# The down product of an expert tile in odd steps, three behind its up product, with two buffers for its input

## The chip, the cores and the metric

The kernel runs on one core of a Trainium2 chip. The metric is the device time of one execution in microseconds (us); the median of several runs is given. The profile and the trace are of one execution, taken by the hardware profiler.

## The reference

For one sequence of 2048 tokens of width 128 (16 heads of width 8) the reference computes a layer norm, and from it two branches whose results are multiplied:

```
xn = layernorm(x)
s  = causal attention(xn) with a relative position bias, softmax, output projection
g  = silu(mixture of 16 experts(xn)); top 2 of 16 per token, renormalized
     expert: h = silu(xf @ W1.T) * (xf @ W3.T);  y = h @ W2.T;  layernorm(y) * gm + bt
out = x + s * g
```

W1 and W3 have 256 rows, W2 has 128. The change is in the place of `y = h @ W2.T`.

## The kernel before

**Attention.** The heads are taken in 4 groups of 4. A group is 40 steps; step `at` is step `u = at % 40` of group `at // 40`, 160 steps in all. A step is one block of 128 keys against up to 512 queries (`STEPS`, line 69). In each step TensorE forms the scores of the four heads in two pairs (line 483, two matmuls for a pair), VectorE adds the bias where the block is near the diagonal (line 789, four instructions, one for a head), ScalarE takes the exponential pair by pair (line 652), and TensorE multiplies with the values one step later (line 470, "the value product" below). The scores of a pair have one buffer in PSUM: the scores of a step wait for the exponentials of the same pair of the step before. Blocks on the diagonal have only 384, 256 or 128 columns. These narrow blocks and the other biased ones lie mostly in even steps: u = 0, 2, 6, 8, 10, 14, 16, 18, 20, 22, 26, 28, 30, 32, 34 are biased, and u = 1, 3, 9, 11 of the odd ones; u = 10, 20, 32 (and 2) have 256 columns, u = 22, 34 (and 3, 11) 128, u = 18, 30 (and 1, 9) 384, the others 512.

**Experts.** The tokens are sorted by expert into 48 tiles of 128 rows. Tile `s` goes through the attention steps like this: the up product (`pe_up`, line 522, eight fp32 instructions) in step 30 + 2s; ScalarE's tanh on it (line 708) in the same step; VectorE's `dve_hidden` (lines 795 and 798), which makes the input `hidden` of the down product, in the next step; the down product (`pe_down`, line 532, four instructions) in step 32 + 2s, just ahead of the next tile's up product. Then the layer norm: `dve_centre` (lines 803, 805, 807) on VectorE in the step of the down product, the inverse root on GpSimd (lines 1165 and 1168), `dve_scale` (line 816) one step later, and in that step on the SP queue the store of the tile (line 1145) and the fetch of the weights of tile s + 4 (line 1100; there are four weight buffers). Every fourth tile, TensorE also turns four tiles of tokens (line 512) and ScalarE copies them (line 714).

**What sets the order.** Every engine's queue is written out by hand from tables of steps. TensorE's order in a step is: scores, then the extras of `pe_between` (a row-maximum window, line 432; the shift, line 441; a turn of a finished output, line 456; the down product; the up product; a turn of tokens), then the value product of the step before. VectorE's order in a step is: bias, `dve_hidden`, `dve_scale`, the copy of a finished output (line 764), the reduce of a window (line 734), the shift, the division of an output (lines 771 to 776), `dve_centre`. Windows stand at u = 17, 19, 21, 23, 25, 26, 29, 31, the shift at u = 33, copies of outputs at u = 0, 4, 12, 24, turns of outputs at u = 2, 6, 14, 26. The SP queue runs the same steps in order and also loads the operands of the next group at u = 1 to 8. GpSimd first makes the inverse roots of all tiles, then waits for the last store, then issues 32 indirect gathers (line 1307, eight for each of four token blocks) that bring the expert results back to token order; VectorE mixes a block (`dve_mix`, lines 825 and 829) in steps 134, 141, 145 and 149, after its eight gathers.

The tables that the change touches:

```
TILE_STEP = 30
TILE_EVERY = 2
UP_AT = {TILE_STEP + TILE_EVERY * s: s for s in range(LOOP_TILES)}
DOWN_AT = {u + TILE_EVERY: s for u, s in UP_AT.items()}
UP_LAST = max(DOWN_AT)
```

Of the kernel before, what the change touches and what calls it, by code (L numbers as in the profile page):

```python
# [15 lines left out]
P = 128  # L16
# [29 lines left out]
FF = 256  # L46
# [33 lines left out]
TILE_STEP = 30  # L80
TILE_EVERY = 2
UP_AT = {TILE_STEP + TILE_EVERY * s: s for s in range(LOOP_TILES)}
DOWN_AT = {u + TILE_EVERY: s for u, s in UP_AT.items()}
TURN_AT = {TILE_STEP + TILE_EVERY * (TB * m - 1): m for m in range(LOOP_TILES // TB)}
WINDOW_AT = {u: w for w, u in enumerate((17, 19, 21, 23, 25, 26, 29, 31))}
SHIFT_STEP = 33
# [10 lines left out]
START_STEP, SLOT_STEP, ROW_STEP, FETCH_STEP = 12, 13, 15, 17  # L97
UP_LAST = max(DOWN_AT)
LATE = (G - 1) * NS
# [45 lines left out]
def build(nc, x, w_t, bqk, rows, rel, router_t, experts, hot, mask, ident, tri, iota, partition, ones, head_of, out):  # L145
    ctx = ExitStack()

    def sb(name, shape, dt=F32):
        return ctx.enter_context(nc.sbuf_tensor(name, shape, dt))

    def sem(name):
        return ctx.enter_context(nc.semaphore(name))
# [6 lines left out]
    with ctx:  # L159
# [38 lines left out]
        is_safe = sb("is_safe", [P, T * H])  # L198
        o_sb = [sb(f"o_sb{b}", [P, CH]) for b in range(2)]
        bv_rows = o_sb[0][:, 0:P]  # L200
        l_rcp = sb("l_rcp", [P, QC, GH])
        part_max = sb("part_max", [P, GH, C])
        safe_sums = sb("safe_sums", [P, C])
# [5 lines left out]
        at = 0  # L209
# [16 lines left out]
        late = work[:, P_BUFS * GH * CH:]  # L226
# [6 lines left out]
        at = WB * WROW  # L233
# [3 lines left out]
        at += TB * P  # L237
        gate = late[:, at:at + FF]
        at += FF
        hidden = late[:, at:at + FF]  # L240
        at += FF
        slot_y = [late[:, at + b * D:at + (b + 1) * D] for b in range(YB)]
        chosen = [a[:, :].rearrange("p (t d) -> p t d", d=D) for a in (xnT, xn[:, :, :].rearrange("p t d -> p (t d)"))]
# [25 lines left out]
        up_ps = ps[:, 4, :]  # L269
        down_ps = ps[:, 5, 0:D]  # L270
# [90 lines left out]
        down_in_psum = sem("down_in_psum")  # L361
# [89 lines left out]
        def pe_out_turn(s, g, c, uses):  # L451

            nc.tensor.wait_ge(s["out_copied"], PRIME + g * C + ORDER.index(c) + 1)
            nc.tensor.wait_ge(s["misc_free"], PRIME + uses)
            for t in range(QC):
                last = nc.tensor.transpose(misc_ps[:, t * P:(t + 1) * P], o_sb[ORDER.index(c) % 2][:, t * P:(t + 1) * P],  # L456
                                           ident_sb[:, :])
            last.then_inc(s["misc_ready"], 1)
# [67 lines left out]
        def pe_down(s):  # L526

            nc.tensor.wait_ge(hidden_ready, s + 1)
            if s:
                nc.tensor.wait_ge(y_centred_ready, s)  # L530
            for f in range(FF // P):
                last = nc.tensor.matmul(down_ps, hidden[:, f * P:(f + 1) * P],  # L532
                                        expert_w[s % WB][:, 2 * FF + f * D:2 * FF + (f + 1) * D],
                                        start=(f == 0), stop=(f == FF // P - 1))
            last.then_inc(down_in_psum, 1)
# [23 lines left out]
        def pe_between(at):  # L559
# [27 lines left out]
            if at in OUT_TURN_AT:  # L587
                pe_out_turn(att, *OUT_TURN_AT[at], USE["out_turn", *OUT_TURN_AT[at]])
            if at in DOWN_AT:
                pe_down(DOWN_AT[at])  # L590
            if at in UP_AT:
# [201 lines left out]
        def dve_hidden(s, steps):  # L793
            nc.vector.wait_ge(gate_ready, s + 1)
            steps.did(nc.vector.scalar_tensor_tensor(out=gate, in0=gate, scalar=1.0, in1=up_ps[:, 0:FF],  # L795
                                                     op0=ALU.add, op1=ALU.mult))
            steps.wait()
            nc.vector.scalar_tensor_tensor(out=hidden, in0=gate, scalar=0.5, in1=up_ps[:, FF:2 * FF],  # L798
                                           op0=ALU.mult, op1=ALU.mult).then_inc(hidden_ready, 1)

        def dve_centre(s, steps):
            nc.vector.wait_ge(down_in_psum, s + 1)
            steps.did(nc.vector.bn_stats(y_st6[:, :], down_ps))  # L803
            steps.wait()
            nc.vector.bn_aggr(y_mv[:, s % 2, :], y_st6[:, :]).then_inc(y_stats_ready, 1)  # L805
            nc.vector.wait_ge(y_stats_ready, s + 1)
            nc.vector.scalar_tensor_tensor(out=y_centred[s % 2][:, :], in0=down_ps, scalar=y_mv[:, s % 2, 0:1],  # L807
                                           in1=expert_w[s % WB][:, 3 * FF:3 * FF + D], op0=ALU.subtract,
                                           op1=ALU.mult).then_inc(y_centred_ready, 1)

        def dve_scale(s):
            nc.vector.wait_ge(y_rstd_ready, 2 * (s + 1))
            nc.vector.wait_ge(y_centred_ready, s + 1)
            if s >= YB:
                nc.vector.wait_ge(slot_y_out[s % YB], 16 * (s // YB))
            nc.vector.scalar_tensor_tensor(out=slot_y[s % YB], in0=y_centred[s % 2][:, :],  # L816
                                           scalar=y_rstd[:, s % 2:s % 2 + 1],
                                           in1=expert_w[s % WB][:, 3 * FF + D:WROW], op0=ALU.mult,
                                           op1=ALU.add).then_inc(slot_y_ready, 1)
# [163 lines left out]
        def dve_safe(steps, c):  # L983
            sums = l_all[:, QC * c:QC * (c + 1), :].rearrange("p t h -> p (t h)")
            ok = is_safe[:, QC * H * c:QC * H * (c + 1)]
            steps.wait()
            steps.did(nc.vector.tensor_scalar(ok, sums, SAFE_SUM, None, ALU.is_le))
            steps.wait()
            steps.did(nc.vector.scalar_tensor_tensor(out=ok, in0=sums, scalar=1.0 / SAFE_SUM, in1=ok,
                                                     op0=ALU.is_ge, op1=ALU.mult))  # L990
            steps.wait()
            steps.did(nc.vector.tensor_reduce(safe_sums[:, c:c + 1], ok, AX.X, ALU.min))

        def dve_between(at, steps):

            g, u = divmod(at, NS)
            if at - 1 in UP_AT:
                dve_hidden(UP_AT[at - 1], steps)
            if at - 1 in DOWN_AT:
                dve_scale(DOWN_AT[at - 1])  # L1000
            if at in COPY_AT:
# [23 lines left out]
            if at in OUT_TURN_AT:  # L1025
                done, c = OUT_TURN_AT[at]
                dve_out_norm(att, steps, done * GH, c, USE["out_turn", done, c])
                if done == G - 1 and c != ORDER[-1]:
                    nc.vector.wait_ge(att["misc_free"], PRIME + USE["out_turn", done, c] + 1)
                    dve_safe(steps, c)  # L1030
            if at in DOWN_AT:
                dve_centre(DOWN_AT[at], steps)
# [512 lines left out]
```

## Time and profile before

| | us |
|---|---|
| median of 3 runs | 500.55 (499.75 to 500.56) |
| the profiled execution | 498.45 |
| its span, first to last instruction | 496.3 |
| TensorE busy, share of the span | 429.0 (86%) |
| ScalarE busy | 318.4 (64%) |
| VectorE busy | 287.9 (58%) |
| GpSimd busy | 115.7 (23%) |

A busy time is a union of instructions; matmuls are pipelined and their ends are modelled, so what a matmul costs is better read from the start of one to the start of the next. PE is TensorE's matmuls, PEld its weight loads, DVE is VectorE, ACT is ScalarE, POOL is GpSimd, SPq the SP queue. A bracket at the end of a row of the timeline is the idle time of the engine just before it and what ended it.

### The profile page before, as it was taken

The page shows a single profiled execution, that of the slowest core. Times are in us where ns is not written, and L with a number is a line of the kernel's source. Part 1 is how long each engine was busy: PE and PEld are TensorE (multiplying, and loading weights), DVE is VectorE, ACT ScalarE, POOL GpSimd, SP SyncE. Part 2 cuts the span into 40 slices and gives each one's busy share as a digit, 9 for nine tenths or more (in the row PEclk, how much of TensorE's full clock was granted, in tenths as well). Part 3 has the DMA queues.
Part 4 walks back from the last instruction along what each step waited for, and adds up shares of the span by engine and source line. Part 5 has one row for each costly group of instructions (what it writes and reads, how often), then busy time and mean ns, then how long its engine had stood idle before and what let it go on. Part 6 is the DMA issues. An engine that isn't in the chain of part 4 may idle for free.

```text
span 496.3 us, 8373 instructions
## 1 busy us (share of the span) xinstructions
PE 429.0 (86%) x2863; PEld 179.6 (36%) x2863; DVE 287.9 (58%) x955; ACT 318.4 (64%) x427; POOL 115.7 (23%) x191
## 2 busy tenths in 40 slices
PE   8479888986599899998999899998999898988981
PEld 3245332121144344443444345443444432121420
DVE  5734567544063766775673766776673665677522
ACT  1744566486267577776667577776667577988750
POOL 4210021777111111111111111111111116773000
PEclk9866797699599999999999999999999899999997
DMA  5340769731113387442433388442433101121010
GB/s 150 106 115 17 256 226 268 198 142 53 53 50 118 121 244 203 140 139 81 133 124 118 118 226 208 157 135 83 133 124 97 54 11 48 50 55 28 21 44 27
DMA packets 38468, 57.95 MB, mean 117 GB/s; under 512 B 5330, under 2 KB 28306, under 8 KB 38418
## 3 DMA queue, kind: packets, MB, share of 16 engines
q1 hardware_dynamic: 35088, 51.75, 34.5%
q0 software_dynamic: 2624, 5.40, 3.7%
q8 instruction: 25, 0.41, 0.3%
q10 hardware_dynamic: 708, 0.21, 0.2%
q14 instruction: 23, 0.19, 0.1%
HBM read 43.61 MB, written 13.66 MB: 115 GB/s over the span
## 4 chain that ended last, share of the span: by engine, by line
PE 52%; ACT 22%; DVE 12%; POOL 7%; issue 4%; DMA 1%; DVEq 0%; POOLq 0%; ACTq 0%
ACT work L652 20%; PE ps L483 15%; PE ps L470 14%; PE ps L522 9%; POOL slots_in L1297 6%; PE ps L532 4%; DVE ps L789 4%; PE ps L1324 2%; PE ps L1348 2%; PE ps L456 1%; DVE o_sb L764 1%; PE ps L547 1%; PE ps L512 1%; PE ps L555 1%; DVE row_max L734 1%
## 5 line engine op out<-in xcount | busy, mean ns | idle before, releaser
L652 ACT ACTIVATE work<-ps 128x1024 f32<-128x1024 f32 (+3 forms) x320 | 271.5, 895 | 123.7 <-DVE ps L789 70.0
L483 PE MATMUL ps<-aug 73*128 73x512 bf16 (+3 forms) x640 | 164.8, 363 | 26.6 <-ACT work L652 23.6
L470 PE MATMUL ps<-work,v_aug 128*9 128x512 f32 (+3 forms) x1280 | 152.8, 550 | 0.5 <-ACT work L652 0.4
L789 DVE TENSOR_TENSOR ps<-ps,bias_pm 128x256 f32<-128x256 f32 (+1 forms) x304 | 95.3, 377 | 51.2 <-PE ps L483 49.9
L483 PEld LDWEIGHTS ps<-aug 73*128 73x128 bf16 x640 | 43.6, 99 | 200.8 <-ACT work L652 156.3
L1165 POOL TENSOR_SCALAR y_eps<-y_mv 128x1 f32<-128x1 f32 x48 | 10.6, 222 | 235.9 <-DVE y_mv L805 235.9
L522 PE MATMUL ps<-work 128*128 128x128 f32 x384 | 51.6, 278 | 0.0
L522 PEld LDWEIGHTS ps<-work 128*128 128x128 f32 x384 | 47.6, 195 | 0.1
L1297 POOL DMA_INDIRECT slots_in<-xn,slot_i x32 | 31.1, 971 | 27.8 <-DVE slot_i L962 18.3
L734 DVE TENSOR_REDUCE row_max<-ps 128x8 f32<-128x512 f32 x32 | 22.1, 690 | 26.0 <-PE ps L432 25.8
L764 DVE COPY o_sb<-ps 128x512 f32<-128x512 f32 x16 | 11.1, 692 | 40.7 <-PE ps L470 40.7
L470 PEld LDWEIGHTS ps<-work,v_aug 128*9 128x9 f32 x1280 | 19.0, 89 | 41.8 <-issue 28.9
L532 PE MATMUL ps<-work 128*128 128x128 f32 x192 | 30.0, 279 | 0.0
L1168 POOL TENSOR_TENSOR y_rstd<-y_eps,neg_half 128x1 f32<-128x1 f32 x48 | 27.3, 568 | 8.8 <-POOL y_eps L1165 8.8
L532 PEld LDWEIGHTS ps<-work 128*128 128x128 f32 x192 | 27.3, 194 | 3.8 <-DVE work L798 1.0
L795 DVE SCALAR_TENSOR_TENSOR work<-work,ps 128x256 f32<-128x256 f32 x48 | 20.1, 418 | 12.5 <-ACT work L708 11.9
L803 DVE BATCH_NORM_STATS2 y_st<-ps 128x6 f32<-128x128 f32 x48 | 14.0, 292 | 19.9 <-PE ps L532 19.6
L708 ACT ACTIVATE work<-ps 128x256 f32<-128x256 f32 x48 | 18.6, 387 | 8.4 <-PE ps L522 7.5
L798 DVE SCALAR_TENSOR_TENSOR work<-work,ps 128x256 f32<-128x256 f32 x48 | 20.2, 421 | 1.6
L807 DVE SCALAR_TENSOR_TENSOR y_centred<-ps,y_mv,work 128x128 f32<-128x128 f32 x48 | 16.8, 351 | 1.7
L1307 POOL DMA_INDIRECT xnT<-slots_out,slot_i x16 | 15.9, 992 | 7.4 <-issue 4.6
L816 DVE SCALAR_TENSOR_TENSOR work<-y_centred,y_rstd,work 128x128 f32<-128x128 f32 x48 | 16.6, 346 | 1.1 <-POOL y_rstd L1168 0.8
(123 smaller groups left out, 277.8 us busy)
## 6 DMA issues: line engine op xcount, KB each, us to landing
work<-in_experts SPq DMA_DIRECT2D x48, 512.0 KB, 3.4
aug<-parts_dram SPq DMA_DIRECT2D x28, 288.0 KB
slots_in<-bias_pm SPq DMA_DIRECT2D x4, 768.0 KB, 9.5
work<-slots_in SPq DMA_DIRECT2D x12, 256.0 KB, 2.8
slots_out<-work SPq DMA_DIRECT2D x48, 64.0 KB, 1.5
parts_dram<-work SPq DMA_DIRECT2D x12, 192.0 KB, 5.0
bias_pm<-bias_dram SPq DMA_DIRECT2D x4, 512.0 KB, 7.2
aug<-parts_dram POOLq DMA_DIRECT2D x4, 288.0 KB, 4.1
```

The source lines that it names most:

```text
L470: last = nc.tensor.matmul(out_ps[h * COLS:h * COLS + VW, col:CH], v[:, j, h, :], prob[buf][:, h, 0:n], start=(u in FIRST_STEP), stop=(u in ...
L483: nc.tensor.matmul(pair_ps[pair][:, i, 0:n], aug[b][0:ROWS, 1, j // QC, h, j % QC * P:(j % QC + 1) * P], aug[b][0:ROWS, 0, c, h, CH - n:CH ...
L522: last = nc.tensor.matmul(up_ps[:, f * P:(f + 1) * P], expert_w[s % WB][:, f * P:(f + 1) * P], slot_xT[:, s % TB, :], start=True, stop=True)
L532: last = nc.tensor.matmul(down_ps, hidden[:, f * P:(f + 1) * P], expert_w[s % WB][:, 2 * FF + f * D:2 * FF + (f + 1) * D], start=(f == 0), ...
L652: nc.scalar.activation(prob[buf][:, 2 * pair:2 * pair + 2, 0:n], pair_ps[pair][:, :, 0:n], ACT.Exp).then_inc(s["probs_ready"], 1)
L708: nc.scalar.activation(gate, up_ps[:, 0:FF], ACT.Tanh, scale=0.5).then_inc(gate_ready, 1)
L734: nc.vector.reduce_max(row_max[:, c, :, t:t + WT].rearrange("p h t -> p t h"), misc_ps.rearrange("p (t h k) -> p t h k", t=WT, h=GH), AX.X ...
L789: nc.vector.tensor_tensor(view, view, bias_pm[:, bass.ds(head + h, 1), first:first + n].rearrange("p h n -> p (h n)"), ALU.add).then_inc(s ...
L795: steps.did(nc.vector.scalar_tensor_tensor(out=gate, in0=gate, scalar=1.0, in1=up_ps[:, 0:FF], op0=ALU.add, op1=ALU.mult))
L798: nc.vector.scalar_tensor_tensor(out=hidden, in0=gate, scalar=0.5, in1=up_ps[:, FF:2 * FF], op0=ALU.mult, op1=ALU.mult).then_inc(hidden_re ...
L1168: nc.gpsimd.tensor_tensor(y_rstd[:, s % 2:s % 2 + 1], y_eps[:, :], neg_half[:, 0:1], ALU.pow).then_inc(y_rstd_ready, 1)
L1297: pool.indirect_dma_start(out=slots_in[:, :], out_offset=bass.IndirectOffsetOnAxis(ap=slot_i[:, k, t:t + 1], axis=0), in_=xn[:, t, :], in_ ...
```

## The change

The down product of a tile goes from step 32 + 2s to step 33 + 2s, that is from the even step of the next up product into the odd step after it. What hangs on the same table moves by a step as well: `dve_centre` and the inverse root into odd steps, `dve_scale`, the store and the fetch of weights into even steps. As `hidden` of the next tile is then written before this tile's down product has read it, there are two buffers, and `dve_hidden` waits for the down product two tiles earlier.

```
-DOWN_AT = {u + TILE_EVERY: s for u, s in UP_AT.items()}
+DOWN_AT = {u + TILE_EVERY + 1: s for u, s in UP_AT.items()}
...
+        other_hidden = sb("other_hidden", [P, FF])
...
-        hidden = late[:, at:at + FF]
+        hidden = [late[:, at:at + FF], other_hidden[:, :]]
...
-                last = nc.tensor.matmul(down_ps, hidden[:, f * P:(f + 1) * P],
+                last = nc.tensor.matmul(down_ps, hidden[s % 2][:, f * P:(f + 1) * P],
...
-            nc.vector.scalar_tensor_tensor(out=hidden, in0=gate, scalar=0.5, in1=up_ps[:, FF:2 * FF],
+            if s >= 2:
+                nc.vector.wait_ge(down_in_psum, s - 1)
+            nc.vector.scalar_tensor_tensor(out=hidden[s % 2], in0=gate, scalar=0.5, in1=up_ps[:, FF:2 * FF],
```

`UP_LAST`, the last step whose inverse roots GpSimd makes before it waits for the stores, becomes 127 instead of 126.

## Rows read from the trace of the kernel before

**Rows 1.** Stretches: one head group; busy PE, PEld, DVE, ACT, POOL; clock; DMA.

```profile
273.90:385.60 111.70, 104.09 (x777) 49.68 (x773) 72.07 (x235) 77.11 (x106) 15.77 (x40) 1.00 0.47 142
```

**Rows 2.** Chain that ended last, step 79 (one of a repeated pattern): start, us, engine.

```profile
272.59 1.95 ACT work L652 x2
```

**Rows 3.** Timeline of TensorE, steps 77, 78 and the start of 79: start, us.

```profile
266.46 1.04 PE L483 MATMUL ps<-aug 73*128 73x512 bf16 x4
267.43 1.05 PE L470 MATMUL ps<-work,v_aug 128*9 128x512 f32 x8
268.41 1.30 PE L483 MATMUL ps<-aug 73*128 73x512 bf16 x4
269.54 0.61 PE L532 MATMUL ps<-work 128*128 128x128 f32 x4
269.99 1.06 PE L522 MATMUL ps<-work 128*128 128x128 f32 x8
270.97 1.04 PE L470 MATMUL ps<-work,v_aug 128*9 128x512 f32 x8
271.95 1.04 PE L483 MATMUL ps<-aug 73*128 73x512 bf16 x4
```

**Rows 4.** Timeline of TensorE, step 84 (u = 4): scores straight to the down product.

```profile
285.45 1.04 PE L483 MATMUL ps<-aug 73*128 73x512 bf16 x4 [0.29 <-ACT work L652]
286.32 0.61 PE L532 MATMUL ps<-work 128*128 128x128 f32 x4
```

**Rows 5.** Timeline of TensorE, narrow step 74 (u = 34), second pair.

```profile
257.95 0.28 PE L483 MATMUL ps<-aug 73*128 73x128 bf16 x2 [0.63 <-ACT work L652]
258.07 0.66 PE L532 MATMUL ps<-work 128*128 128x128 f32 x4
```

**Rows 6.** Timeline, all engines, steps 80 to 82 (u = 0 to 2).

```profile
277.58 0.69 DVE L764 COPY o_sb<-ps 128x512 f32<-128x512 f32 x1 [1.80 <-PE ps L470]
278.19 0.29 DVE L803 BATCH_NORM_STATS2 y_st<-ps 128x6 f32<-128x128 f32 x1
...
278.73 0.35 DVE L807 SCALAR_TENSOR_TENSOR y_centred<-ps,y_mv,work 128x128 f32<-128x128 f32 x1
...
278.99 1.42 DVE L789 TENSOR_TENSOR ps<-ps,bias_pm 128x256 f32<-128x256 f32 x4
...
280.65 0.39 PE L483 MATMUL ps<-aug 73*128 73x256 bf16 x2 [1.28 <-ACT work L652]
```

**Rows 7.** Timeline, step 66 (u = 26): window, then a turn of an output.

```profile
235.85 0.63 PE L456 MATMUL ps<-ident_sb,o_sb 128*128 128x128 f32 x4 [1.09 <-DVE row_max L734]
```

**Rows 8.** Timeline of VectorE, steps 71 and 72 (step 71 starts at 250.03).

```profile
250.27 0.42 DVE L798 SCALAR_TENSOR_TENSOR work<-work,ps 128x256 f32<-128x256 f32 x1
...
251.33 0.69 DVE L734 TENSOR_REDUCE row_max<-ps 128x8 f32<-128x512 f32 x1 [0.38 <-PE ps L432]
...
252.31 1.45 DVE L789 TENSOR_TENSOR ps<-ps,bias_pm 128x256 f32<-128x256 f32 x4 [0.28 <-PE ps L483]
```

**Rows 9.** DMA issues of the page: what, queue, count, size, us to landing.

```profile
work<-in_experts SPq DMA_DIRECT2D x48, 512.0 KB, 3.4
```

**Rows 10.** Timeline, from step 127: last tile, first and last gather, last mix.

```profile
406.47 1.04 PE L483 MATMUL ps<-aug 73*128 73x512 bf16 x4
...
408.38 0.35 DVE L816 SCALAR_TENSOR_TENSOR work<-y_centred,y_rstd,work 128x128 f32<-128x128 f32 x1 [0.82 <-POOL y_rstd L1168]
...
408.84 1.46 DVE L789 TENSOR_TENSOR ps<-ps,bias_pm 128x256 f32<-128x256 f32 x4
...
411.12 1.11 POOL L1307 DMA_INDIRECT xnT<-slots_out,slot_i  x1 [2.78 <-DMA slots_out<-work]
...
451.16 1.15 POOL L1307 DMA_INDIRECT xn<-slots_out,slot_i  x1 [0.30 <-issue]
...
453.86 0.87 DVE L825 TENSOR_SCALAR xn<-xn,weight 128x128 f32<-128x128 f32 x4 [1.03 <-DMA xn<-slots_out,slot_i]
```

**Rows 11.** Timeline of TensorE, step 122, an up product at half clock.

```profile
394.73 1.92 PE L522 MATMUL ps<-work 128*128 128x128 f32 x8
```

## The prediction

> **What bounds the kernel now.** I read the stretches first. In one head group TensorE is busy 104.09 of 111.70 us, ScalarE 77.11, VectorE 72.07, and the clock is granted in full [rows 1]. So no group can lose more than what TensorE idles; by busy time that is 7.6 us. [...]
>
> Next the chain that ended last: through the expert stretch it runs in turn over ScalarE's two exponentials of an odd step (1.95 us [rows 2]) and TensorE's work of the even step. The timeline shows why. From the scores of step 77 to those of step 79 pass 5.49 us [rows 3]. ScalarE starts 0.64 after the odd scores [rows 2, 3] and ends at 2.59; only then can the second pair of the even step's scores run, and behind it stand down (0.45), up (0.98), value product (0.98). TensorE is idle ahead of that pair, and has its longest list right after it. So odd steps are bound by ScalarE, even steps by TensorE.
>
> **The change, part by part.** Steps are named by u, their place in a group of 40.
>
> *A plain pair.* In the odd step the down product goes between scores and value product. A full set of scores takes 0.87 to a down product when nothing waits [rows 4], down 0.45, and into the value product I allow 0.09 (up takes 0.98 for eight instructions, of which 0.9 are two downs' worth). Then 0.98 for the value product and 0.87 for the even scores: up starts 3.26 after the odd scores, against 269.99 - 266.46 = 3.53 now [rows 3]. The second pair is asked for at about 2.83, ScalarE is done at 2.59, so ScalarE no longer holds it. Gain 0.27, of the 0.45 that moved; I take 0.26. This holds for u = 8, 16, 28, 38, 40 (next group's 0): 1.3 us a group.
>
> *Narrow even steps, and u = 24 and 36 behind one* (u = 20, 22, 24, 32, 34, 36). There the odd step's TensorE list is shorter, or the even one's scores are, and the second pair waits 0.63 at u = 34 [rows 5]. The down product fits into that idle time whole: 0.45 each, 2.7 a group. At u = 20 and 32 the hole is just that wide, so 0.45 is the upper bound and 0.26 (the plain pair's) the lower; I take the upper, as the hole is seen in the row.
>
> *u = 18, 30*, behind a window and ahead of 384 columns: between 0 and 0.26, I take 0.14. *u = 6, 14*, behind the copy of an output: same bounds, 0.13. Together 0.5.
>
> *u = 0 to 4.* VectorE now does a copy (0.69) and then `dve_centre` (278.19 to 279.08) ahead of the bias of u = 1, which so starts at 278.99, and TensorE waits 1.28 at u = 2 [rows 6]. The change takes the centre out of u = 0 and the bias starts 0.8 sooner; but the centre then stands behind `dve_hidden` in u = 1 and holds the bias of u = 2 where it was. At u = 2 no centre follows the division of the output, so the bias of u = 3 is about 0.5 sooner. I follow 0.52 to the scores of u = 4, and there the down product is gone too: 0.97.
>
> *u = 10 to 12.* Bias at u = 9, then hidden, then a centre of 0.9, then the bias of u = 10: some 0.7 late. ScalarE has slack and gives most back; I keep 0.15 of the 0.45 at u = 12.
>
> *u = 26.* TensorE waits 1.09 for the reduce of a window before it can turn an output [rows 7]. `dve_scale` (0.35 [rows 10]) moves into that even step ahead of the reduce, so the wait grows by about as much: 0.45 - 0.38 = 0.07.
>
> Per group 1.3 + 2.7 + 0.5 + 0.97 + 0.15 + 0.07 = 5.7.
>
> *VectorE in odd steps* has to take the centre without making the next bias late. With a window (steps 71 and 72, step start 250.03) hidden ends at 0.66, the reduce at 1.99 [rows 8]; with scores, window and 0.45 down is done near 1.8 (an estimate from these rows), so the centre runs 1.99 to 2.88. The bias waits for its scores anyway until about 2.7 at u = 20 (0.2 late; ScalarE has about as much to spare) and longer at u = 18, where the value product ahead is full. That margin is thin.
>
> *The new wait* (`dve_hidden` for the down product two tiles earlier) is met two steps before. Behind it are queued the second hidden instruction, window, centre, the next bias, and behind those ScalarE and the next up. No row shows its own cost; 0 to 0.1 us each, off the path in most steps, I take 0, for hidden ends 0.6 ahead of the reduce's start [rows 8]. *The second buffer* costs nothing in time.
>
> *SP queue.* Store and fetch move into even steps, behind the operand loads of u = 2 to 8 and the token load. A fetch lands 3.4 us after issue [rows 9] and is needed four steps, over 10 us, later: nothing. *GpSimd* moves along by a step: nothing, until the end.
>
> *The end.* The last down product goes to step 127, its scale to step 128, behind that step's bias. Now the first gather starts 4.65 after the scores of step 127 (411.12 - 406.47), 2.39 after the scale ends [rows 10]. After: step 128's bias starts 2.37 + 0.45 = 2.82 after those scores, takes 1.46, the scale 0.35, then 2.39: 7.02. The gathers slip by 2.37 against the loop. They run 40.04 us from first to last, and the last mix waits 1.03 for them [rows 10]: so they set the end already, and the slip is paid in full.
>
> **Sum.** Down products leave even steps from 32 on. Steps 32 to 40: 3 x 0.45 + 2 x 0.26 = 1.87. Two groups: 11.4. Steps 120 to 126: 0.97 + 0.13 + 0.45 (step 126 has no up and just loses its down) = 1.55. At step 127 the loop is 14.8 ahead, the gathers 14.8 - 2.37 = 12.4. I take off 0.2 for the new wait and the margins: 12.2. The profiled execution took 498.45 (span 496.3), 2.1 below the median of 500.55; the sum gives 486.3 for it, and 488.4 against the median, which I predict.
>
> **Rivals.**
> *A: VectorE's margin gives way.* The centre of the odd step holds the bias at a third of the even steps, as worked out for u = 10 (0.3 lost), and the narrow steps' 0.45 shrinks to 0.15. For: the thin margin in rows 8. Against: ScalarE waits in these steps anyway. Per group 5.7 - 6 x 0.3 - 5 x 0.26 = 2.6; 1 + 5.2 + 1 - 2.4 = 4.8 gained: 495.7.
> *B: slower.* TensorE's idle time is only handed on: each odd step becomes longer by the 0.45 that the even step loses, as the even scores then wait for ScalarE all the same. The loop gains nothing, and the tail's 2.37 are paid, as the gathers set the end: 502.9. It decides if the gain per group is under 1 us. For: 93% busy [rows 1]. Against: the 0.63 in rows 5 and the 1.28 in rows 6 are real holes.
> *C: the tail is hidden.* If the gathers are not what ends last, 14.8 count: 485.8. Against: the 1.03 of rows 10.
> *D: the clock.* In step 122 an up product took 1.92 instead of 1.06, at the lower granted level, right after the wait at u = 2 [rows 3, 11]; the same wait in the two groups before had no such effect. The Trainium skill ("TensorE: Matmul & The Clock Gate", Part 1) has a monitor of recent activity that runs free of the kernel's steps; the trace agrees, in that equal waits fare differently. As a mechanism here, shifted steps can lose that stretch or meet one in each group. One costs (1.92 - 1.06) + 0.45 = 1.3: 487.1 with none, 491 with three.
>
> **How the numbers follow.** Forecast (with D's best end) 0.56, C 0.1, A 0.18, D's bad end 0.06, no change 0.03, B 0.07. The range: below, C and a lost half-clock stretch give 484.5. Above, A's 495.7, taken as 496. Left out are B, no change and the edges, some 0.15 to 0.2. A measurement tells about 0.2%, 1 us. Faster: 0.9; within 0.2%: 0.03; slower: 0.07.
>
> **What would show it.** Right: a group takes about 106 us instead of 111.7; plain pairs 5.22 instead of 5.49; the waits of line 483 for ScalarE ahead of second pairs mostly gone; the bias of u = 1 starts right at the copy's end; the first gather starts about 7 us after the scores of step 127, and the last mix waits over 1 us. Wrong: odd steps longer by 0.45 with even waits unchanged (B), bias instructions that start right at the end of line 807 in most even steps, with ScalarE idle behind them (A), or a last mix that waits for no gather (C).

## The result

The changed kernel takes 483.88 us (median of 4 runs, 482.92 to 485.08); the kernel before, on the same chip, 500.15 (496.6 to 500.56). The ratio is 0.9686, 95% interval 0.9649 to 0.9723: 15.7 us, or 3.1%, faster by the ratio (the two medians lie 16.3 apart). The prediction was 488.4, in a range of 484.5 to 496.0. The sign and the mechanism came true, the size did not: by the ratio the gain is 3.5 us larger than the 12.2 predicted, and the time lies 0.6 below the range.

**Profile after.** The profiled execution took 483.09 us, its span 481.2 (before: 498.45 and 496.3). Lines behind the change carry numbers one to three higher: the scores of line 483 are 484 now, the bias 790, the copy 765.

The stretch of one head group, steps 80 to 120, in the changed kernel (start:end, length, busy PE, PEld, DVE, ACT, POOL, clock, DMA):

```profile
264.50:369.70 105.20, 102.39 (x778) 52.53 (x775) 72.05 (x236) 76.05 (x106) 15.78 (x41) 1.00 0.50 151
```

A group takes 105.2 us; before it took 111.7 [rows 1]. The busy times are nearly those of before: only TensorE's idle time went, from 7.6 to 2.8. The costliest lines of the page show the same in the idle time ahead of the scores and of the bias (the number behind the second bar), first before, then after:

```profile
L483 PE MATMUL ps<-aug 73*128 73x512 bf16 (+3 forms) x640 | 164.8, 363 | 26.6 <-ACT work L652 23.6
...
L789 DVE TENSOR_TENSOR ps<-ps,bias_pm 128x256 f32<-128x256 f32 (+1 forms) x304 | 95.3, 377 | 51.2 <-PE ps L483 49.9
```

```profile
L484 PE MATMUL ps<-aug 73*128 73x512 bf16 (+3 forms) x640 | 161.4, 364 | 15.9 <-ACT work L653 14.4
...
L790 DVE TENSOR_TENSOR ps<-ps,bias_pm 128x256 f32<-128x256 f32 (+1 forms) x304 | 95.1, 377 | 33.0 <-PE ps L484 32.3
```

The timeline of TensorE, steps 77 to 79, to be held against [rows 3]:

```profile
256.88 1.04 PE L484 MATMUL ps<-aug 73*128 73x512 bf16 x4
257.75 0.61 PE L533 MATMUL ps<-work 128*128 128x128 f32 x4
258.29 1.05 PE L471 MATMUL ps<-work,v_aug 128*9 128x512 f32 x8
259.27 1.04 PE L484 MATMUL ps<-aug 73*128 73x512 bf16 x4
260.14 1.06 PE L523 MATMUL ps<-work 128*128 128x128 f32 x8
261.13 1.04 PE L471 MATMUL ps<-work,v_aug 128*9 128x512 f32 x8
262.11 1.04 PE L484 MATMUL ps<-aug 73*128 73x512 bf16 x4
```

The down product stands behind the odd step's scores, and nothing waits: 262.11 - 256.88 = 5.23, where it was 5.49 (predicted 5.22).

The timeline of steps 80 to 84 (u = 0 to 4), against [rows 6]:

```profile
265.37 1.06 PE L523 MATMUL ps<-work 128*128 128x128 f32 x8
...
267.47 0.69 DVE L765 COPY o_sb<-ps 128x512 f32<-128x512 f32 x1 [0.87 <-PE ps L471]
...
268.08 1.42 DVE L790 TENSOR_TENSOR ps<-ps,bias_pm 128x256 f32<-128x256 f32 x4
...
269.73 0.39 PE L484 MATMUL ps<-aug 73*128 73x256 bf16 x2
...
270.44 0.39 PE L484 MATMUL ps<-aug 73*128 73x256 bf16 x2 [0.31 <-ACT work L653]
...
271.00 1.42 DVE L790 TENSOR_TENSOR ps<-ps,bias_pm 128x256 f32<-128x256 f32 x4
...
273.35 0.88 DVE L790 TENSOR_TENSOR ps<-ps,bias_pm 128x128 f32<-128x128 f32 x4
```

The bias of u = 1 starts at the end of the copy, as predicted, and the wait of 1.28 at u = 2 is gone altogether; only the 0.31 behind it stays.

The timeline from step 127 to the last mix, against [rows 10]:

```profile
386.53 1.19 PE L484 MATMUL ps<-aug 73*128 73x512 bf16 x4
...
390.84 0.34 DVE L819 SCALAR_TENSOR_TENSOR work<-y_centred,y_rstd,work 128x128 f32<-128x128 f32 x1
...
393.85 1.11 POOL L1310 DMA_INDIRECT xnT<-slots_out,slot_i  x1 [3.96 <-DMA slots_out<-work]
...
433.37 1.01 POOL L1310 DMA_INDIRECT xn<-slots_out,slot_i  x1 [0.30 <-issue]
...
435.98 0.88 DVE L828 TENSOR_SCALAR xn<-xn,weight 128x128 f32<-128x128 f32 x4 [1.06 <-DMA xn<-slots_out,slot_i]
```

The first gather comes 7.32 behind the scores of step 127 (7.02 predicted, 4.65 before), and the last mix still waits 1.06 for the last gather: the gathers set that mix, as forecast.

**Where the time came from.** A second profile of the kernel before (its experiment is below) reaches the up product of step 30 at 134.39, the changed kernel at 134.41, so these two can be held side by side. From there to the up product of step 124 they take 266.88 and 246.02: 20.86 gained. From there to the first gather 11.02 and 13.42: 2.4 lost. From the first gather to the last mix 42.76 and 42.13: 0.6 gained. From the last mix to the end 42.45 and 45.2: 2.8 lost. The sum is 16.3, as the spans say (497.5 and 481.2). In that last stretch VectorE and ScalarE are busy for the same time in both kernels, TensorE for longer, and the granted clock (third number from the end) is 0.92 before and 0.80 after:

```profile
455.05:497.49 42.44, 27.80 (x191) 10.30 (x191) 15.84 (x44) 21.54 (x28) 0.00 (x0) 0.92 0.10 27
```

```profile
435.98:481.18 45.20, 30.30 (x191) 11.77 (x191) 15.83 (x44) 21.54 (x28) 0.00 (x0) 0.80 0.09 26
```

Of the 20.86, 4.7 are stretches at half clock that stand in the kernel before and not in the changed one; 16.2 are the mechanism. The first profile of before gives the same 16.2: 263.80 - 1.6 (its one such stretch) - 246.02. It reached step 30 some 1.9 us later, which belongs to that execution and not to the change.

### The profile page after: what moved, and what is told of

Its sections match the earlier page's. It is cut to its first block, busy times and chain, and to the rows that moved or that the text cites. A ratio compares the mean times of both kernels' runs of the same rounds, so it can differ in the third digit from the quotient of the medians.

```text
span 481.2 us, 8419 instructions
## 1 busy us (share of the span) xinstructions
PE 423.7 (88%) x2863; PEld 185.7 (39%) x2863; DVE 288.0 (60%) x955; ACT 315.6 (66%) x427; POOL 115.0 (24%) x191
## 4 chain that ended last, share of the span: by engine, by line
PE 58%; DVE 12%; ACT 12%; POOL 8%; issue 5%; DMA 3%; DVEq 0%; POOLq 0%; ACTq 0%
PE ps L471 19%; PE ps L484 18%; ACT work L653 9%; PE ps L523 9%; POOL slots_in L1300 6%; DVE ps L790 4%; PE ps L533 3%; PE ps L1351 1%; PE ps L548 1%; PE ps L457 1%; PE ps L513 1%; DVE o_sb L765 1%; PE ps L504 1%; PE ps L556 1%; DVE row_max L735 1%
## 5 line engine op out<-in xcount | busy, mean ns | idle before, releaser
L484 PE MATMUL ps<-aug 73*128 73x512 bf16 (+3 forms) x640 | 161.4, 364 | 15.9 <-ACT work L653 14.4
L484 PEld LDWEIGHTS ps<-aug 73*128 73x128 bf16 x640 | 44.8, 99 | 185.0 <-ACT work L653 146.4
L523 PE MATMUL ps<-work 128*128 128x128 f32 x384 | 51.0, 276 | 0.0
L523 PEld LDWEIGHTS ps<-work 128*128 128x128 f32 x384 | 48.4, 192 | 4.2 <-issue 1.2
L796 DVE SCALAR_TENSOR_TENSOR work<-work,ps 128x256 f32<-128x256 f32 x48 | 20.1, 418 | 28.5 <-ACT work L709 28.5
L819 DVE SCALAR_TENSOR_TENSOR work<-y_centred,y_rstd,work 128x128 f32<-128x128 f32 x48 | 16.6, 346 | 10.7 <-POOL y_rstd L1171 10.6
L1310 POOL DMA_INDIRECT xn<-slots_out,slot_i x16 | 15.5, 971 | 4.9 <-issue 4.9
L513 PE MATMUL ps<-ident_sb,work 128*128 128x128 f32 x48 | 7.7, 286 | 8.9 <-DMA work<-slots_in 8.9
L533 PE MATMUL ps<-work,other_hidden 128*128 128x128 f32 x96 | 14.9, 277 | 0.0
```

Source lines behind the costliest of these rows:

```text
L484: nc.tensor.matmul(pair_ps[pair][:, i, 0:n], aug[b][0:ROWS, 1, j // QC, h, j % QC * P:(j % QC + 1) * P], aug[b][0:ROWS, 0, c, h, CH - n:CH ...
L523: last = nc.tensor.matmul(up_ps[:, f * P:(f + 1) * P], expert_w[s % WB][:, f * P:(f + 1) * P], slot_xT[:, s % TB, :], start=True, stop=True)
L533: last = nc.tensor.matmul(down_ps, hidden[s % 2][:, f * P:(f + 1) * P], expert_w[s % WB][:, 2 * FF + f * D:2 * FF + (f + 1) * D], start=(f ...
L1310: pool.indirect_dma_start(out=chosen[k][:, t, :], out_offset=None, in_=slots_out[:, :], in_offset=bass.IndirectOffsetOnAxis(ap=slot_i[:, k ...
```

## The experiments

**The product and the centre, each moved alone.** Both kernels keep one part of the change. In the first only VectorE's part moves:

```
+CENTRE_AT = {u + 1: s for u, s in DOWN_AT.items()}
-            if at in DOWN_AT:
-                dve_centre(DOWN_AT[at], steps)
+            if at in CENTRE_AT:
+                dve_centre(CENTRE_AT[at], steps)
...
```

(scale, root, store and fetch likewise).

> The kernel before, with VectorE's part of the change alone: centre, root, scale, store and fetch come one step later, the down product stays in the even step. My theory: most of the gain is TensorE's, as the product fills idle time of the odd steps; VectorE's move alone pays only at u = 0 to 4, about 0.9 us a group, loses some 0.3 at u = 10, and its last scale delays the gathers by 2.4 to 2.7. Two and a half groups give some 1.5, the tail takes 2.5: 500 to 501.5, no faster than the kernel before. Plain pairs stay at 5.49, the wait of 1.28 at u = 2 shrinks to about 0.3. Rival: what was late was VectorE's bias, in all even steps, and the place of the product counts for little: then this kernel has most of the 15.7 and takes about 487 to 490, with plain pairs near 5.25.

Measured: 503.55, ratio 1.0067 (1.0043 to 1.0091), so 3.4 slower than before and 2 above what I expected. Plain pairs are at 5.49 as said and u = 2 gains 0.6, but a group takes 114.55 from up to up instead of 111.75. Step 84 shows why:

```profile
287.02 0.35 DVE L808 SCALAR_TENSOR_TENSOR y_centred<-ps,y_mv,work 128x128 f32<-128x128 f32 x1
...
287.52 0.68 PE L533 MATMUL ps<-work 128*128 128x128 f32 x4 [0.62 <-DVE y_centred L808]
```

The product has one place in PSUM (`ps` in the rows). With its centre one step late, the next down product waits for it: a new wait, which I had not put into the theory. The rival falls, but the additive theory gets no support from this size. The second kernel is the changed one with the same lines, so that its centre goes on to the next even step.

> The changed kernel, with TensorE's part alone: the down product stays in the odd step, but centre, root, scale, store and fetch go one step further, to even steps again. My theory: plain pairs keep 5.23; at u = 0 the centre again stands ahead of the bias of u = 1, so the wait of over 1 us at u = 2 is back and 0.9 us a group is lost; at u = 10 some 0.3 is won; the last scale stands one step later, so the first gather slips by some 2.5 more. 483.9 + 1.5 + 2.5 = 488, within 1. Rival, VectorE's place is what counts: it loses most of the gain, 495 or more. The first gather then comes some 9.8 us after the scores of step 127, against 7.3 in the changed kernel.

Measured: 500.7, ratio 1.0013 (0.999 to 1.0036): the whole gain is gone, where I had expected 488. Plain pairs are 5.23, as predicted. But in the first steps of a group the product waits for the centre again, which stands behind the copy, and the weights come late (that `issue` stands for weights here, the fifth buffer below shows):

```profile
284.51 0.68 PE L534 MATMUL ps<-work 128*128 128x128 f32 x4 [0.75 <-DVE y_centred L811]
...
295.02 1.13 PE L524 MATMUL ps<-work 128*128 128x128 f32 x8 [2.21 <-issue]
```

Both tries carry waits of their own, so neither measures its part. What they show: when one of the two moves alone and the other keeps its place, the next product stands behind the old centre.

**TensorE's part without these waits.** The centre in the even step, but ahead of the copy; a fifth weight buffer; the last tile as in the experiment on the tail below.

```
+                if at in CENTRE_AT:
+                    dve_centre(CENTRE_AT[at], steps)
                 dve_between(at, steps)
...
-WB = 4
+WB = 5
```

> TensorE's part of the change without the two waits that stood in the earlier try of it: the down product in the odd step; the centre in the even step behind its bias and ahead of the copy of an output, so that the next down product does not wait for it; a fifth weight buffer, so that the later fetch is not waited for; the last down product at step 126, so that the tail is that of the changed kernel. My theory, as it now stands: the gain is TensorE's alone, 6 to 6.5 a group, as long as the one place of the product in PSUM is freed in time. Plain pairs 5.23, u = 2 near 5.7, u = 12 nearer to 4.3 than to 4.6, since no centre stands ahead of the bias of u = 10; time 482.5 to 484.5. Rival: the centre has to stand in the odd step, and VectorE's move was half of the gain: waits for the centre or for the bias come back in the first ten steps of a group, and the time is 490 or more.

Measured: 488.46, ratio 0.9771 (0.9727 to 0.9814), 4 above the upper end of what I expected and 12 below the kernel before. From the up product of step 80 to that of step 120 it takes 105.55 us, against 105.19 in the changed kernel and 111.75 before; u = 2 takes 5.74, u = 12 4.20 instead of 4.57. In this group 6.2 of the 6.56 are kept. The rest of the time is lost at u = 26 (8.38 and 7.96 instead of 7.42, with a half-clock stretch behind the first), where the centre now stands ahead of the window's reduce and TensorE waits 1.66 instead of 1.11:

```profile
335.83 0.63 PE L459 MATMUL ps<-ident_sb,o_sb 128*128 128x128 f32 x4 [1.66 <-DVE row_max L737]
```

It is also lost at the end, where the last product waits for the centre ahead of it:

```profile
389.04 0.68 PE L535 MATMUL ps<-work,other_hidden 128*128 128x128 f32 x4 [0.84 <-DVE y_centred L812]
```

The first gather there comes 14.7 behind the up product of step 124, against 13.4.

So the gain of the loop does not need the centre in the odd step: it is TensorE's, if the product's place is free in time. At u = 0 to 4, which give 1.5 of the 6.2, the centre's place ahead of the copy counts as well, and this kernel does not part the two.

**An extra product in odd steps of the kernel before.**

```
...
                     pe_pv(s, (at - 1) // NS, ...)
+                if at - 1 in DOWN_AT:
+                    for f in range(FF // P):
+                        nc.tensor.matmul(out_ps[:, 0:D], zero_w[:, :], w_sb[:, f, :], start=False, stop=False,
+                                         skip_group_check=True)
...
```

(`zero_w` is filled with zeros at the start.)

> The kernel before, with one product of the down product's shape more in each odd step that follows a down product, behind the value product (its left operand is zero and it adds to the output's own bank, so the numbers stay). 48 products of 0.45 are 21.6 us of TensorE's time. My theory: TensorE is idle in odd steps or just ahead of the even step's second pair, by 0.26 in a plain pair and by 0.45 or more in narrow ones, so the idle time takes what the change gained, some 6.4 of the 9.0 in a group, and 2.6 a group are paid: 500 + 6.5, about 506 to 508, with plain pairs at 5.7. Rival, TensorE is the bound and its idle time is only a matter of records: all 21.6 are paid, about 520 to 522. If odd steps were bound by ScalarE with room for the whole product, it would cost nothing: 500.

Measured: 503.01, ratio 1.0052 (1.0034 to 1.007), 2.6 slower, where I had expected 6 to 8. The timeline of step 77 and the start of step 78:

```profile
270.83 0.71 PE L625 MATMUL ps<-w_sb,zero_w 128*128 128x128 f32 x4
271.38 1.03 PE L485 MATMUL ps<-aug 73*128 73x512 bf16 x4
```

One such product takes 0.55 there, 20 of them 11 us a group; the group grows from 111.75 to 114.98, by 3.2. So 7.8 of 11 disappear in idle time. From the up product of step 30 to that of step 124 this kernel takes 7.2 more than the kernel before without its half clock (269.41 and 262.2), yet its time is only 2.6 higher. Its loop shows no half-clock stretch, the two profiles of before show 1.6 and 4.7 us of them, which may be the difference; one profile does not prove it. TensorE as the bound, the rival of this run, is out: that would have been 21.6.

**Second profiles.** First the changed kernel.

> The changed kernel once more, for its spread and a second profile. If the stretch at half clock in step 122 of the kernel before was lost by the change itself (the wait at u = 2 is gone), no such stretch stands in the loop here either. If it comes and goes from run to run, one may stand in the loop, at another step. The time between the start of the profile and step 30 tells whether the 1.9 us ahead of the change's reach belong to the run: 135.65 as in the kernel before, or 133.75 as in the first profile of the changed one. Time: 483.9, within 1.

Measured: 484.63 (481.77 to 488.65), ratio 0.9699 (0.966 to 0.9739). Step 30 comes at 134.48, the steps agree with the first profile within 0.02 except u = 12 of group 1 (5.03 and 4.79), and there is no half-clock stretch in the loop. Then the kernel before.

> The kernel before once more, for a second profile. If the half-clock stretch of step 122 belongs to the wait at u = 2, it may stand here in step 42, 82 or 122; if it came by chance, there is none, and the steps from 120 to 124 take 11.3 as in the other groups instead of 12.9. Step 30 starts at 135.65 again if the 1.9 us ahead of it belong to the kernel, and nearer to 133.8 if they belong to the run. Time 500, within 1.5.

Measured: 499.82, ratio 0.9997 (0.9968 to 1.0027). Step 30 comes at 134.39, so the 1.9 belong to the execution. But three stretches at half clock stand in the loop, at steps 82, 106 and 122. The first, TensorE's timeline:

```profile
278.71 0.39 PE L483 MATMUL ps<-aug 73*128 73x256 bf16 x2 [1.28 <-ACT work L652]
279.42 0.60 PE L483 MATMUL ps<-aug 73*128 73x256 bf16 x2 [0.31 <-ACT work L652]
279.82 1.06 PE L456 MATMUL ps<-ident_sb,o_sb 128*128 128x128 f32 x4
280.67 1.06 PE L532 MATMUL ps<-work 128*128 128x128 f32 x4
281.52 1.56 PE L522 MATMUL ps<-work 128*128 128x128 f32 x8
```

and the same stretch with what lies ahead and behind it (columns as above):

```profile
272.00:279.80 7.80, 6.07 (x44) 2.67 (x41) 5.51 (x17) 4.33 (x6) 0.79 (x2) 0.96 0.32 105
279.80:282.40 2.60, 2.60 (x15) 2.60 (x14) 2.43 (x13) 1.19 (x2) 0.00 (x0) 0.50 0.26 65
282.40:290.00 7.60, 7.31 (x65) 3.59 (x64) 3.86 (x13) 5.20 (x9) 1.06 (x4) 0.99 0.65 215
```

Right behind the wait of 1.28 the granted clock is 0.50, the lower level of 1.2 GHz, through the middle stretch of 2.6 us, and the pair of steps takes 1.5 longer. Steps 106 (behind the 1.1 at u = 26) and 122 lose 1.6 each.

**The wait at u = 2 alone.** First taken from the kernel before: only the centre of u = 0 moves, into u = 1.

```
+CENTRE_AT = {u + (u % NS == 0): s for u, s in DOWN_AT.items()}
...
```

(root, scale, store and fetch of that tile go with it.)

> The kernel before, with one centre of each group moved: that of u = 0 comes in u = 1, behind the bias it used to hold up; every other instruction of TensorE and VectorE keeps its step. My theory: the wait at u = 2 falls from 1.28 to about 0.3, which is worth 0.6 in a group (6.38 from up to up instead of 6.99, as in the kernel that moved all centres), 1.8 in three; and the stretches at half clock that followed that wait in step 122 of one profile and in steps 82 and 122 of the other do not come, 1.6 each: 495 to 497. Rival, those stretches come by chance: 498 to 498.5, with one or two of them in the loop still. Second rival, nothing: 500.

Measured: 495.97, ratio 0.9929 (0.9904 to 0.9954): 3.5 us (2.3 to 4.8) faster, for one centre in twenty. From up to up the three places take 6.37, as expected, and u = 4 gives 0.38 back, so the steps account for 0.24 x 3 = 0.7. The wait is 0.47, and there is no half-clock stretch in the loop. The other 3 or so us, then, are clock; that is an inference from the times, as I have one profile of this kernel. Then the reverse, in the changed kernel: the centre of u = 39 goes back to u = 0.

```
+CENTRE_AT = {u + (u % NS == NS - 1): s for u, s in DOWN_AT.items()}
...
```

> The changed kernel, with one centre of each group put back: that of u = 39 comes in u = 0 of the next group, behind the copy of an output and ahead of the bias of u = 1. My theory: the wait at u = 2 is back, 0.8 a group (6.54 from up to up instead of 5.73), 2.4 in three groups, and with the wait perhaps a stretch at half clock of 1.6 in some of them: 486.5 to 489.5. The prediction's own figure for this place was 0.5 a group: 485.5. Rival, VectorE's order at u = 0 counts for nothing: 484.

Measured: 488.84, ratio 0.9788 (0.9753 to 0.9823), within the expectation but not by the way I had named:

```profile
270.25 0.68 PE L534 MATMUL ps<-work 128*128 128x128 f32 x4 [0.90 <-DVE y_centred L811]
...
289.08 1.13 PE L524 MATMUL ps<-work 128*128 128x128 f32 x8 [0.73 <-issue]
```

At u = 2 there are 6.54, as expected, and 4.40 at u = 4: 1.07 a group, 3.2 in all, here a wait for the product's place. No half clock follows. The rest is the up products of u = 8 to 12, which wait for weights: in group 2 they take 6.13, 5.71 and 5.10 instead of 5.23, 4.94 and 4.57.

**The tail.** The last tile's down product at step 126:

```
-DOWN_AT = {u + TILE_EVERY + 1: s for u, s in UP_AT.items()}
+DOWN_AT = {u + TILE_EVERY + (s < LOOP_TILES - 1): s for u, s in UP_AT.items()}
```

> The changed kernel, with the last tile's down product (and with it its centre, root, scale and store) at step 126 instead of 127, where no up product stands beside it. My theory: the gathers set the end, so the slip of 2.67 from the scores of step 127 to the first gather comes back: the first gather 4.6 to 4.9 after those scores instead of 7.3, and the time 2.4 to 2.7 lower, about 481.3. Rival: the end is set by the attention beside the gathers; then it stays at 483.9 to 484.6 and the last mix waits for no gather.

Measured: 482.59, ratio 0.9668 (0.9618 to 0.9718). The first gather comes 393.85 - 388.92 = 4.93 behind the scores of step 127: the slip is undone. By the ratios 0.9 to 1.5 of the 2.4 are left in the time (0.9686 and 0.9699 for the changed kernel), within the intervals, for in this execution the loop lost 2.0 in steps 88 to 92. The queue of SP (a fetch), TensorE, and the landing of that fetch (the last number of its row, in us from the issue):

```profile
278.59 0.34 SPq L1103 DMA_DIRECT2D work<-in_experts  x1
...
286.79 1.13 PE L523 MATMUL ps<-work 128*128 128x128 f32 x8 [0.72 <-issue]
```

```profile
work<-in_experts SPq DMA_DIRECT2D x1, 512.0 KB, 8.1
```

The weights of step 88 are fetched at 278.59 and land 8.1 us later; the product, which waits for them, starts at 286.79. In the second profile of the changed kernel, on another chip, the same fetch is at 278.98 and lands after 6.1, and the product starts at 286.29 without a wait.

**The tail and the window of u = 26.** The same, and in `WINDOW_AT` 26 becomes 27.

> As the kernel with the last down product at step 126, and the window of u = 26 goes to u = 27. My theory: the wait of 1.1 us at u = 26, where the turn of an output stands behind the reduce of a window in the same step, is not hidden by anything in two of the three groups, so about 1.1 is saved in each of groups 1 and 2 and nothing in group 0 (there it waits for the tokens as well): 2.2 lower than that kernel, about 479. The wait of the first line of the turn goes from 1.1 to under 0.3. Rival: the window in u = 27 costs there what it cost in u = 26, as odd steps are full now: same time as that kernel.

Measured: 479.16, ratio 0.9578 (0.953 to 0.9626). In step 106 the turn waits no more:

```profile
334.54 0.60 PE L457 MATMUL ps<-ident_sb,o_sb 128*128 128x128 f32 x4
```

u = 26 takes 5.89 instead of 7.42, u = 28 0.22 more: 1.3 a group in two groups. The waits for weights are there too (0.67, 0.23 and 1.15).

**A fifth weight buffer**, in the changed kernel and in the last one.

> The changed kernel with a fifth weight buffer, so that a tile's weights are fetched one tile earlier. My theory: the up products of u = 8 to 12 wait for weights in the changed kernel (1.2 and 1.7 us in its two profiles, 1.8 more on the other chip), as the fetch is issued some 7 us ahead of its use there and lands late beside the operand loads of the next group; those waits go: 1.2 to 3.5 lower, 481 to 483. Rival, these waits are covered: 484.

Measured: 483.2, ratio 0.9669 (0.9632 to 0.9707), just above the 481 to 483 expected, 0.7 and 1.4 below the two medians of the changed kernel, which the interval doesn't tell apart. The idle time of the up products falls from 1.2 and 1.7 us to 0.6, and u = 12 of group 1 takes 4.57.

> The kernel with the last down product at step 126 and the window at u = 27, with a fifth weight buffer as well. My theory: its waits for weights (0.67, 0.23 and 1.15 in group 2, 5.9 in the whole run) go, of which 2.1 show in the steps from up to up: 476 to 477.5, the fastest of all. Rival: 479.

Measured: 477.68, ratio 0.9569 (0.9541 to 0.9598), 0.2 above what I expected and the fastest of all; steps 88 to 92 take 5.23, 4.93 and 4.58, so the waits are gone:

```profile
284.59 1.06 PE L524 MATMUL ps<-work,other_weights 128*128 128x128 f32 x8
...
289.52 1.06 PE L524 MATMUL ps<-work 128*128 128x128 f32 x8
```

Against the one without the buffer the intervals overlap. That the last tile, the window and the buffer together beat the changed kernel is clear: 0.9569 against 0.9686.

## Why the prediction was right, and where it was wrong

**Right: what bounds, and the plain and narrow steps.** ScalarE held the second pair of even steps while TensorE idled, and the product filled that time. Plain pairs 5.23 (5.22 predicted); steps 32 to 40 give 1.86 (1.87); the extra product shows the idle time directly, and the kernel with the centre at another place shows that it is TensorE's move that pays. VectorE's margin in odd steps held: the narrow even steps and those behind them gained 0.37 to 0.50 each, where rival A had 0.15. Rival B falls to the changed kernel itself: from scores to scores the odd step did grow by 0.44 (259.27 - 256.88 = 2.39, before 1.95), as B said, but the even step shrank by 0.70 (2.84, before 3.54), as its second pair no longer waits.

**The step that failed first: "u = 0 to 4".** I took 0.97 a group; it is 1.42. Counted from the up product of u = 0, the bias of u = 2 was at 5.88 and is at 5.63, so not "where it was" but 0.25 sooner; the bias of u = 3 was at 9.00 and is at 7.98, 1.02 sooner and not 0.5. The rows of the kernel before, for the 265.37, 271.00 and 273.35 shown above:

```profile
275.48 1.06 PE L522 MATMUL ps<-work 128*128 128x128 f32 x8
...
281.36 1.42 DVE L789 TENSOR_TENSOR ps<-ps,bias_pm 128x256 f32<-128x256 f32 x4
...
284.48 0.90 DVE L789 TENSOR_TENSOR ps<-ps,bias_pm 128x128 f32<-128x128 f32 x4
```

Three such places make 1.35 of the error.

**"u = 26".** I let `dve_scale` lengthen the wait and kept 0.07. The wait is still 1.11, and 0.39 is gained, 0.6 more than predicted in two groups. In step 106 of the changed kernel:

```profile
332.01 0.38 PE L433 MATMUL ps<-key_blocks,q_hi 128*128 128x256 bf16 x2
...
332.42 0.34 DVE L819 SCALAR_TENSOR_TENSOR work<-y_centred,y_rstd,work 128x128 f32<-128x128 f32 x1
...
332.68 0.68 DVE L735 TENSOR_REDUCE row_max<-ps 128x8 f32<-128x512 f32 x1
...
333.51 0.63 PE L457 MATMUL ps<-ident_sb,o_sb 128*128 128x128 f32 x4 [1.11 <-DVE row_max L735]
```

The reduce starts 0.67 behind its window's product and the scale fits in between. Before it was 0.65:

```profile
346.12 0.39 PE L432 MATMUL ps<-key_blocks,q_hi 128*128 128x256 bf16 x2 [0.22 <-DVE row_max L734]
...
346.77 0.68 DVE L734 TENSOR_REDUCE row_max<-ps 128x8 f32<-128x512 f32 x1
```

The wait is the way from window to turn, and nothing is added to it here. Where VectorE is later the scale does lengthen the wait: with the centre alone moved, the bias ahead of it starts 0.15 before the window's product instead of 0.45, and the wait is 1.47.

The two terms, u = 0 to 4 and u = 26, explain the loop: predicted 1.87 + 11.4 + 0.97 = 14.2 up to step 124, measured 16.2. The others nearly cancel: u = 6, 14, 18 and 30 give 0.72 a group instead of 0.5, the narrow steps 2.55 instead of 2.7. The lower end of the range was made of rival C and the clock alone, so it left no room for terms of the loop that were too small.

**Rival D, the clock.** I read the half-clock stretch of step 122 as a chance event worth 1.3 at best, because the same wait went without it in two groups. It follows the long waits of the kernel before in some executions (1.6 us in one profile, 4.7 in the other), and the change removes the wait at u = 2. Shortening that wait to 0.47 by itself gave 3.5 us, only 0.7 of them in the steps. So the clock may be a second part of the error, but not even its sign is shown: against 1.6 to 4.7 to be gained in the loop stand 1.4 (second profile of the changed kernel) to 2.8 (first) lost between the last mix and the end, where the granted clock was 0.85 and 0.80 instead of 0.92. The fastest kernel, which has the change too, takes 42.80 us there at 0.91, so this loss comes and goes and is not tied to the change.

**The end.** The slip is 2.67 (2.37 predicted); the last mix still waits for the gathers, so rival C falls. That it is paid in full the time does not show: undone, it gave 0.9 to 1.5, within the intervals. Unforeseen: the gathers run 39.5 instead of 40.04.

**"SP queue: nothing".** The time fits in the changed kernel, the reason does not. The fetch was over 10 us ahead of its use in the kernel before (10.3, 10.7 and 11.2 for steps 88 to 92); one step later it is 7.3, 8.5 and 7.0 ahead. And the 3.4 of [rows 9] are a median that hides the fetches beside the operand loads: in the first profiles these three took 5.8, 8.2 and 9.7 to land before, and 5.8, 7.1 and 6.4 after. The up products, which never waited for weights before, do so for 1.2 and 1.7 us in its two profiles, and for 5.5 in that of the kernel with the earlier last tile. The margin is used up: with centre and fetch one step later still, in the kernel with the product alone moved, these waits are 9.0 us.

**"New wait, 0"** was right: hidden's second half follows the first at 269.85 - 269.40 = 0.45. What I did not see is the opposite wait: the product has a single place in PSUM, and the gain is there only if the centre has read it before the next product comes.

The sum: 14.2 became 16.2 in the loop, the net loss up to the first gather 2.4 instead of the 1.8 that the prediction's terms make (2.37 less 0.58 for steps 126 and 127), the gathers 0.6 shorter: 14.4. The clock adds between 1.6 - 2.8 = -1.2 and 4.7 - 1.4 = 3.3, so 13.2 to 17.7, and the measured 15.7 lies inside; its interval, 13.9 to 17.6, holds the 14.4 without the clock as well. How much half clock the loop of a mean execution holds stays open: two profiles of each kernel don't settle it. Nor does the mean granted clock of whole executions, 0.930 for six of the changed kernel and 0.934 for twenty of the one before on the same chip, as more than half of what is missing there to the full clock is missing ahead of step 30 (in the first 134 us of the second profiles it is 0.82 in the changed kernel and 0.80 in the one before), where the change does nothing.

## What to carry to other kernels

A product can move into a step in which another engine is the bound, for the price of what doesn't fit into the idle time; move its consumer with it if its output has one place. A wait of 1.3 us on TensorE cost twice in three of six cases here, once as idle time and once as half clock behind it, so weigh it by more than its length. And take a fetch's landing from the place where it is issued, not from the median of all of them.

## What the hardware did that I had not expected

Behind equal waits of 1.28 and 0.31 at u = 2 the granted clock fell to 0.50 in three of the six cases of the two profiles of the kernel before, for 2.6 us or more, and stayed at 1.00 in the others. It fell too behind the wait of 2.21 for weights in step 88 of the kernel with the product alone moved, and behind one of the two waits of 1.66 at u = 26 of the kernel with the centre ahead of the copy. With the extra product in odd steps the first wait at u = 2 is 0.64, the same pair of steps takes 6.99 three times, and the clock stays at 1.00. The Trainium skill ("TensorE: Matmul & The Clock Gate", Part 1) says that the engine's recent activity decides about the clock: the shorter wait behind a fuller odd step agrees with that, as one profile of that kernel shows it.

The same fetch landed 6.1 us behind its issue in one execution and 8.1 in another on another chip; why the landing differs was not tried.
